# Second attention of a four-stage gated block: the product Wq Wk^T is formed once on the chip, and scores are taken against the context itself

**Trace summary.** One profiled execution on the slowest core, in us unless ns is written; L12 is line 12 of the kernel. 1 busy time (PEld: TensorE's weight loads), 2 busy tenths in 40 slices (PEclk: granted clock), 3 DMA queues, 4 the chain that ended last, 5 costly groups with the idle time before them and its releaser, 6 DMA issues. The chain is left out here.

```text
span 1027.5 us, 25098 instructions
## 1 busy us (share of the span) xinstructions
PE 930.1 (91%) x7074; PEld 762.7 (74%) x7074; DVE 768.7 (75%) x2574; ACT 748.8 (73%) x2136; POOL 524.5 (51%) x992
## 2 busy tenths in 40 slices
PE   4999999999999999999999699997999966677775
PEld 3888888888888888888888555546999965344443
DVE  3788888888888888888888645536666684989984
ACT  4788878888888888888888565554555524799996
POOL 3544444445444544444443422364444492788885
PEclk9999999999999999999999889998999988999999
DMA  8100000000000000012000000001111000000001
GB/s 215 38 2 22 21 20 0 20 20 20 0 20 20 20 0 20 20 54 89 0 1 2 22 1 0 1 1 31 32 31 31 21 1 1 11 31 20 31 31 42
DMA packets 26539, 24.78 MB, mean 24 GB/s; under 512 B 5248, under 2 KB 25856, under 8 KB 26496
## 3 DMA queue, kind: packets, MB, share of 16 engines
q1 hardware_dynamic: 26208, 24.26, 8.0%
q10 hardware_dynamic: 288, 0.00, 0.0%
HBM read 20.06 MB, written 4.19 MB: 24 GB/s over the span
## 5 line engine op out<-in xcount | busy, mean ns | idle before, releaser
L375 POOL TENSOR_SCALAR probs<-probs,rowinv 128x128 f32<-128x128 f32 x256 | 96.0, 375 | 290.0 <-DVE rowinv L553 290.0
L678 PE MATMUL bank<-kH,q_st 128*128 128x256 f32 x512 | 148.9, 312 | 3.5 <-DVE q_st L534 2.4
L440 ACT ACTIVATE q_st<-bank 64x256 fp32r<-64x256 f32 x256 | 96.5, 377 | 56.9 <-PE bank L664 53.4
L679 PE MATMUL bank<-kL,q_st 128*128 128x256 f32 x512 | 133.8, 283 | 0.0
L449 ACT ACTIVATE probs<-probs,negmax 128x256 f32<-128x256 f32 x256 | 127.8, 499 | 0.0
L688 PE MATMUL bank<-ident,probs 128*128 128x128 f32 x768 | 126.0, 273 | 1.0 <-DVE probsT L557 0.7
L534 DVE SCALAR_TENSOR_TENSOR q_st<-bank,q_st 64x256 fp32r<-64x256 f32 x256 | 108.1, 422 | 25.1 <-ACT q_st L440 15.6
L376 POOL TENSOR_SCALAR probs<-probs,rowinv 128x256 f32<-128x256 f32 x256 | 123.4, 482 | 0.0
L701 PE MATMUL bank<-probsT,v_sb 128*64 128x256 f32 (+1 forms) x1024 | 111.5, 338 | 1.5 <-DVE oL L512 1.5
L547 DVE CUSTOM_DVE_ANT_0 probs<-bank,mask 128x256 f32<-128x256 f32 x256 | 107.5, 420 | 0.0
L678 PEld LDWEIGHTS bank<-kH,q_st 128*128 128x128 f32 x512 | 97.8, 191 | 5.8 <-DVE q_st L534 3.4
(11 more groups left out here) (234 smaller groups left out, 2768.9 us busy)
## 6 DMA issues: line engine op xcount, KB each, us to landing
x_all<-in_x_dram SPq DMA_DIRECT2D x16, 256.0 KB, 2.8
ctx_sb<-in_ctx_dram SPq DMA_DIRECT2D x16, 256.0 KB, 3.0
ctx<-in_ctx_dram SPq DMA_DIRECT2D x16, 256.0 KB, 2.7
out_dram<-x_all SPq DMA_DIRECT2D x16, 256.0 KB, 2.2
raw<-in_L_xattn_W_q_dram SPq DMA_DIRECT2D x1, 1024.0 KB, 8.2
raw<-in_L_xattn_W_o_dram SPq DMA_DIRECT2D x1, 1024.0 KB, 11.3
raw<-in_L_ffn_w_gate_dram SPq DMA_DIRECT2D x1, 1024.0 KB, 7.5
raw<-in_L_ffn_w_up_dram SPq DMA_DIRECT2D x1, 1024.0 KB, 10.2
```

The source lines that it names most:

```text
L440: act.activation(q_st[rows, p % 2, h, :], q_bank[rows, 0:SEQ], ACT.Copy, scale=DK ** -0.5).then_inc(q_high, 1)
L678: pe.matmul(ps, qt, kH[:, par, :], start=True, stop=False)
L679: i = pe.matmul(ps, qt, kL[:, par, :], start=False, stop=True)
```

**Starting point.**

| what | value |
|---|---|
| time, median of 3 (lowest to highest) | 1030.05 us (1029.66 to 1030.25) |
| span of the profiled execution | 1027.5 us |
| busy in the span: PE, DVE, ACT, POOL | 930.1, 768.7, 748.8, 524.5 us |
| first operation of the second attention (L204, ACT) | at 697.51 us |
| 721.2 to 790.0 us, eight steps (68.8 us): busy PE, DVE, ACT, POOL | 68.80, 46.34, 36.92, 32.58 us |
| granted TensorE clock there, share of full speed | 1.00 |
| twelve key matmuls of a step (L1092, wk3): first start to last start | 791.64 to 793.01 us |

**Reference program.**

```python
def _L1_xattn_ref(q_in, k_v, Wq, bq, Wk, bk, Wv, bv):   # q_in: layer norm of x, k_v: the context
    q = q_in @ Wq + bq
    k = k_v @ Wk + bk
    v = k_v @ Wv + bv
    sim = jnp.einsum('bid,bjd->bij', q, k) * 256 ** (-0.5)
    attn = jax.nn.softmax(sim, axis=-1)
    return jnp.einsum('bij,bjd->bid', attn, v)
x = x + jnp.tanh(g_xattn[1]) * _L1_xattn_ref(_layernorm(x), ctx, Wq, bq, Wk, bk, Wv, bv)
```

**Change tried.** At the start of the second stage the kernel turns Wq and Wk, multiplies Wq Wk^T in fp32 (`fold_weights`), and takes from the biases a vector on the query side (`keyT` = Wk bq), a row vector (`rowW` = Wq bk) and a constant (`rowC` = bq bk). The split of the product and of Wv moves there too, from the start of the third stage. In the third stage keys are no longer projected: scores are (xn Wqk + keyT) times the context. The term that belongs to the key bias, one number for each query row (`au`), is computed by DVE from `mxn` and `rowW` and carried into the exponent's bias. Scores alternate between two banks.

```diff
+                def turn_weights():
+                    for w, done in ((0, w3_in[0]), (1, w3_in[1])):
+                        pe.wait_ge(done, 16)
+                        for j in range(KD):
+                            for m in range(KD):
+                                i = pe.transpose(y_bank[w][:, j * D + m * P:j * D + (m + 1) * P],
+                                                 w3R[w][:, m, j * P:(j + 1) * P], ident[:, :])
+                        i.then_inc(u_T, 1)
+
+                def fold_weights():
+                    pe.wait_ge(u_qT, 1)
+                    pe.wait_ge(u_kT, 2)
+                    for m in range(KD):
+                        for j in range(KD):
+                            i = pe.matmul(qq_bank[:, m * D:(m + 1) * D], wqT[:, j, m * P:(m + 1) * P], wkT[:, j, :],
+                                          start=(j == 0), stop=(j == KD - 1))
+                    i.then_inc(u_mm, 1)
...
                         if f == 7 and inside(c0, k + 1, NC):
                             down1(c0 + k + 1)
+                            if isinstance(c0, int) and c0 + k == -1:
+                                fold_weights()
...
                     if isinstance(c0, int) and c0 + k == -1:
+                        act.wait_ge(u_mm, 1)
+                        act.activation(flat(wqkH), qq_bank[:, :], ACT.Copy).then_inc(u_high, 1)
+                        high_part(act, THIRD)
                         magnitudes(act, 2, ternary[2])
...
@@ POOL, batch_normalise
             pool.wait_ge(a_xT, nth(b))
+            pool.wait_ge(a_u, nth(TB * b))
             pool.sem_inc(pool_goes, 1)
             pool.tensor_tensor(mxn[:, :, :], mxc[:, :, :], mrs[:, :].unsqueeze(2).to_broadcast([P, TB, D]),
...
@@ ACT, third stage
                     if inside(b0, k + 1, NB):
-                        act.wait_ge(a_k, nth(b + 2))
+                        act.wait_ge(a_q, nth(b + 2))
                         for m in range(KD):
-                            act.activation(akH[:, m, :], k_b[:, m * SEQ:(m + 1) * SEQ], ACT.Identity, bias=bkT[:, m:m + 1]).then_inc(a_kH, 1)
+                            act.activation(aqH[:, m, :], q_b[:, m * SEQ:(m + 1) * SEQ], ACT.Identity, bias=keyT[:, m:m + 1]).then_inc(a_qH, 1)
...
@@ DVE, third stage
                         low(acL[:, par, :, :], halves(cT_b), acH[:, par, :, :], a_cTL)
-                    if isinstance(b0, int) and b0 + k == -2:
-                        for i in range(THIRD, len(splits)):
-                            low_part(dve, i)
+                        dve.wait_ge(m_xn, nth(b + 3))
+                        dve.wait_ge(a_u, nth(TB * (b + 2)))
+                        for t in range(TB):
+                            dve.scalar_tensor_tensor(out=adot[:, t, :], in0=mxn[:, t, :], scalar=1.0, in1=rowW[:, :], op0=ALU.mult,
+                                                     op1=ALU.mult, accum_out=au[:, par, t:t + 1]).then_inc(a_u, 1)
                     if inside(b0, k + 1, NB):
-                        low_biased(KD * (b + 1), a_kH, akL, k_b, bkT, akH, a_kL)
-                        low_biased(KD * (b + 1), a_qH, aqL, q_b, bqT, aqH, a_qL)
+                        low_biased(KD * (b + 1), a_qH, aqL, q_b, keyT, aqH, a_qL)
...
                         dve.wait_ge(a_s, nth(b + 2))
-                        dve.tensor_reduce(aneg[:, :], halves(s_b), AXX, ALU.max, negate=True).then_inc(a_max, 1)
-                        dve.wait_ge(a_max, nth(b + 2))
-                        dve.tensor_scalar(abias[:, :], aneg[:, :], SCALE, None, ALU.mult).then_inc(a_bias, 1)
+                        dve.tensor_reduce(aneg[:, :], halves(s_bank3[1 - par]), AXX, ALU.max, negate=True).then_inc(a_max, 1)
+                        dve.wait_ge(a_u, nth(TB * (b + 2)))
+                        dve.tensor_scalar(au[:, 1 - par, :], au[:, 1 - par, :], rowC[:, 0:1], None, ALU.add).then_inc(a_max, 1)
+                        dve.wait_ge(a_max, nth(3 * (b + 1) + 2))
+                        dve.tensor_tensor(anm[:, :], aneg[:, :], au[:, 1 - par, :], ALU.subtract).then_inc(a_max, 1)
+                        dve.wait_ge(a_max, nth(3 * (b + 2)))
+                        dve.tensor_tensor(abias[:, :], anm[:, :], au[:, 1 - par, :], ALU.add).then_inc(a_bias, 1)
+                        dve.wait_ge(a_bias, nth(2 * (b + 1) + 1))
+                        dve.tensor_scalar(abias[:, :], abias[:, :], SCALE, None, ALU.mult).then_inc(a_bias, 1)
                         dve.wait_ge(a_exp, nth(TB * (b + 2)))
                         dve.wait_ge(a_res, nth(TB * (b + 1)))
                         dve.reciprocal(ainv[:, :], asum[:, :]).then_inc(a_inv, 1)
...
@@ PE, third stage
                     if inside(b0, k + 1, NB):
-                        pe.wait_ge(a_cTL, nth(b + 2))
-                        pe.wait_ge(a_kL, nth(KD * (b + 1)))
-                        if isinstance(b0, int) and b0 + k == -1:
-                            pe.wait_ge(w_low, len(splits) - 1)
-                        rows(k_b, w3[1], acH[:, nxt, :, :], acL[:, nxt, :, :], a_k)
+                        pe.wait_ge(a_xTL, nth(b + 2))
+                        pe.wait_ge(a_qL, nth(KD * (b + 1)))
+                        rows(q_b, (wqkH, wqkL), axH[:, nxt, :, :], axL[:, nxt, :, :], a_q)
...
                     if inside(b0, k + 1, NB):
-                        pe.wait_ge(a_xTL, nth(b + 2))
-                        pe.wait_ge(a_qL, nth(KD * (b + 1)))
-                        rows(q_b, w3[0], axH[:, nxt, :, :], axL[:, nxt, :, :], a_q)
+                        pe.wait_ge(a_cTL, nth(b + 2))
                         pe.wait_ge(a_vb, nth(b + 1))
-                        by_token(v_b, acH[:, nxt, :, :], acL[:, nxt, :, :], w3[2][0], w3[2][1], a_v)
+                        if isinstance(b0, int) and b0 + k == -1:
+                            pe.wait_ge(w_low, len(splits) - 1)
+                        by_token(v_b, acH[:, nxt, :, :], acL[:, nxt, :, :], wv3H, wv3L, a_v)
...
                     if inside(b0, k + 1, NB):
-                        pe.wait_ge(a_kL, nth(KD * (b + 2)))
                         pe.wait_ge(a_qL, nth(KD * (b + 2)))
-                        pe.wait_ge(a_exp, nth(TB * (b + 1)))
-                        by_token(s_b, aqH, aqL, akH, akL, a_s)
+                        pe.wait_ge(a_exp, nth(TB * b))
+                        by_token(s_bank3[nxt], aqH, aqL, acH[:, nxt, :, :], acL[:, nxt, :, :], a_s)
```

More of the change, by code:

```diff
@@ L87, in flamingo @@
         gb2 = sb("gb2", [P, D])
-        w3 = [tuple(sb(n + part, [P, KD, D], F32R) for part in "HL") for n in ("wq3", "wk3", "wv3")]
+        wqkH, wqkL = (sb(n, [P, KD, D], F32R) for n in ("wqkH", "wqkL"))
+        wv3H, wv3L = (sb(n, [P, KD, D], F32R) for n in ("wv3H", "wv3L"))
         bqT, bkT = sb("bqT", [P, KD]), sb("bkT", [P, KD])
+        keyT = sb("keyT", [P, KD])
+        rowW, rowC = sb("rowW", [P, D]), sb("rowC", [P, 1])
         gbv = sb("gbv", [P, D])
@@ L96, in flamingo @@
         biases_scaled = sem("biases_scaled")
+        u_T, u_qT, u_kT, u_mm, u_vec, u_high, u_low, u_vecs = (sem(n) for n in (
+            "u_T", "u_qT", "u_kT", "u_mm", "u_vec", "u_high", "u_low", "u_vecs"))
         const_done, const_bf16 = sem("const_done"), sem("const_bf16")
@@ L197, in flamingo @@
                   (V2R[:, :], V2H[:, :], V2L[:, :], w2_in[2], 32)] + [
-                  (flat(w3R[i]), flat(w3[i][0]), flat(w3[i][1]), w3_in[i], 16) for i in range(3)]
+                  (flat(w3R[2]), flat(wv3H), flat(wv3L), w3_in[2], 16)]
         WKV, WQ, WO, SECOND, THIRD = 0, 1, 2, 3, 6
@@ L236, in flamingo @@
         a_xT, a_xTH, a_xTL, a_cT, a_cTH, a_cTL = (counted(n) for n in ("a_xT", "a_xTH", "a_xTL", "a_cT", "a_cTH", "a_cTL"))
-        a_k, a_kH, a_kL, a_q, a_qH, a_qL, a_v, a_vb = (counted(n) for n in ("a_k", "a_kH", "a_kL", "a_q", "a_qH", "a_qL", "a_v", "a_vb"))
+        a_q, a_qH, a_qL, a_v, a_vb, a_u = (counted(n) for n in ("a_q", "a_qH", "a_qL", "a_v", "a_vb", "a_u"))
         a_s, a_max, a_bias, a_exp, a_inv, a_pT, a_pTs, a_o, a_res = (counted(n) for n in (
@@ L768, in flamingo @@
         fqH, fqL = (sb(n, [P, CH], F32R, p2) for n in ("fqH", "fqL"))
+        wqT, wkT = (sb(n, [P, KD, D], F32, p2) for n in ("wqT", "wkT"))
+        bkB = sb("bkB", [P, KD, P], F32, p2)
         x_bank, p_bank, h_bank, qq_bank, y_bank = bank[0:2], bank[2], bank[3:5], bank[5], bank[6:8]
@@ L838, in step @@
                             dve.tensor_tensor(fxL[:, j, :], x_bank[j][:, :], fxH[:, j, :].bitcast(F32), ALU.subtract).then_inc(f_xTL, 1)
+                        if isinstance(c, int) and c == 0:
+                            dve.wait_ge(u_T, 2)
+                            dve.tensor_copy(flat(wkT), y_bank[1][:, :]).then_inc(u_kT, 1)
+                            for j in range(KD):
+                                i = dve.tensor_copy(bkB[:, j, :], bkT[:, j:j + 1].to_broadcast([P, P]))
+                            i.then_inc(u_kT, 1)
                         dve.wait_ge(f_pH, nth(c + 1))
@@ L842, in step @@
```

(51 more changed lines are left out.)

**Estimate beforehand.** DVE's chain was to bound the step once TensorE's work shrank: 1.1 us more in each of 13 steps, +14 us; with the edges (+2.5, -3, -1 us) about +13 us, so 1043 us, range 1029 to 1052.

**Outcome.** The edit cost 1.9% of the run time.

The changed kernel took 1049.63 us (median of 4, 1048.90 to 1050.22) against 1029.86 us of the kernel before in the same session: a ratio of 1.0194, 95% interval 1.018 to 1.0208, or 19.8 us slower. The profiled execution has a span of 1047.1 us, 19.6 us over that of before, and a mean granted TensorE clock of 0.974 (0.979 before).

The account below looks back on a forecast made before the run.

Parts of the forecast that it names:

- TensorE bounds the step, and DVE's list takes it over once TensorE is 1.5 us shorter: Second attention's step: TensorE busy throughout 8.69 us; dropping keys takes about 1.5 us of matmuls, then DVE's chain bounds it.
- The 0.4 us of slack: Steady step before the change: query low parts ended only some 0.4 us before the score matmuls began.
- The dot products cancel against the key low parts that go: DVE's chain in each step: two key low parts (0.87 us) go, two dot products of the same shape come.
- Three more small operations add 0.6 us to a step: DVE's chain before the exponentials: three more dependent small operations of about 0.2 us each, 0.6 us.
- Dot products and POOL's centring (the next batch's tokens less their mean) collide, 0.9 us a step: Each step: DVE's dot products and POOL's centring both read SBUF alone and take turns, 0.9 us more.
- The step: about 9.8 us, 1.1 us over before, times 13: Steps of the second attention: about 8.9 us without slack, 9.8 us with the collision; over 13 steps +14 us.
- At the edges: second stage 2.5 us longer, third 3 us shorter at its start and 1 us shorter at its end: Outside the steps: preparing weights delays second stage about 2.5 us; third begins some 3 us shorter, ends 1 us shorter.

**Why the prediction was right, and where its sizes were off.**

The main cause of the measured loss is the row term that the change computes for the key bias, all of it on VectorE: two dot products and three more small operations in each step. With the term left out and the folded product, the two score banks and the new order kept, the kernel took 1015.86 us: 33.8 us less than the changed kernel's 1049.63 us and 13.2 us less than the kernel before in the same session. Folding the weights is a gain; the term turned it into a loss of 19.8 us.

The prediction said slower, 1043 us, within 1029 to 1052 us. Its mechanism for the steady steps holds; the end of the third stage it had wrong in sign. Its steps one by one:

- *TensorE bounds the step, and DVE's list takes it over once TensorE is 1.5 us shorter.* Right. In the changed kernel TensorE was busy 64.65 of 77.30 us over eight steps, and its score matmuls waited 13.9 us in twelve steps for the low part of the queries. The 0.4 us of slack in the kernel before was right as well.
- *The dot products cancel against the key low parts that go.* Nearly right. Undisturbed, two dot products took about 0.7 us of DVE's list (0.35 us from the start of one to that of the next). The key low parts that went took 0.78 us of it by the same measure, where the prediction took 0.87 us for both.
- *Three more small operations add 0.6 us to a step.* Mechanism right, size 0.5 us. With one small operation in place of the four the step fell from 9.55 to 9.02 us, and the kernel by 10.7 us to 1038.94 us, part of it near the end.
- *Dot products and POOL's centring (the next batch's tokens less their mean) collide, 0.9 us a step.* Right. The second dot product took 1.25 us where the first took 0.41 us. With POOL's centring held back until they are done both take 0.42 us, and the kernel took 1039.76 us, 9.9 us less: 6.1 us in twelve steady steps and 2.9 us in the last three. A steady step gained 0.56 us and not 0.84 us, as POOL's later addition then held one of DVE's small operations for 0.28 us.
- *The step: about 9.8 us, 1.1 us over before, times 13.* It was 9.55 us, with 9.98 us at two turns of the loop, over twelve steps: 11.2 us instead of 14. The thirteenth was one of the long ones at the end.
- *At the edges: second stage 2.5 us longer, third 3 us shorter at its start and 1 us shorter at its end.* This is the step that failed. The second stage grew by 3.3 us and the start of the third gave back 1.2 us; but the end of the third, from its last steady step on, grew by 6.7 us, where -1 us was taken. There POOL clips the quantised weights of the last stage, in three operations of 7.07 us that hold back DVE's multiplications and additions of even 128x2 numbers. Before, one such operation had to pass between the maximum and the exponentials; four had to pass now, and the step where the clips begin grew from 14.66 to 22.34 us. Where the first clip falls counts as well: with POOL's centring held back it began later in the row of four, which then passed within one clip, and that step took 15.42 us. Without the clips the changed kernel took 1031.86 us and the kernel before 1019.29 us: the clips cost the first 17.8 us and the second 9.9 us. The prediction had the mechanism, for the steady steps, and didn't ask where else POOL runs beside DVE, though in the kernel before an operation on 128x2 numbers already lasted 6.12 us.

Term by term the forecast of +13 us thus missed the measured +19.8 us by errors that partly cancel: about 3 us too much in the steady steps, against 7.7 us too little at the end, 1.8 us at the start of the third stage and 0.8 us in the second. With the steady steps sized as measured and the rest as it stood, the forecast would have been about 1040 us: that 1043 us came as near as it did is in part luck.

**What to carry to other kernels.**

Count what a change puts on every engine's own list, not only what it takes from the busiest: here a second chain, DVE's, ended only 0.4 us before TensorE needed it, and with that chain made longer the 1.5 us less of TensorE's work brought nothing. Before an operation with two SBUF inputs, or a small multiplication or addition from SBUF to SBUF, is added on DVE, look at what POOL runs at that moment in every phase of the loop, the last steps included; such an operation in a dependent row can be held by a long POOL operation, and all behind it with it. And ask whether a term is needed at all: one that is constant along the softmax's axis cancels.

**What was not expected of the hardware.**

- POOL's clip (maximum, then minimum, 128x2048 bf16 to bf16) took 7.07 us, while its 128x2048 multiply-and-add from f32 took 1.99 us and the one that writes bf16 1.90 us in the kernel before. Whether the operations, the type of the input or working in place makes the difference wasn't tried.
- How long a DVE operation is held depends on its form. Two-input subtractions or additions of 128x2 numbers that met a clip got through in the middle of it, 4.5 us after its start (issued at 845.37 us, through at 849.79 us, in a clip from 845.30 to 852.37 us; with POOL's centring held back, through at 838.13 us in a clip that began at 833.62 us), while the multiplication by a constant right behind them stayed until the clip ended (850.02 to 852.38 us). A dot product of 128x256 numbers with both inputs in SBUF likewise got through 4.8 us after a clip began (with the four small operations cut to one: 845.59 to 849.07 us, clip from 844.30 us). The reciprocal of 128x2 numbers took its usual 0.17 us within a clip. Why the clip lets one form in earlier than another wasn't settled.
- The maximum over 128x512 scores in PSUM took 0.69 us in all steps, beside POOL's work or not.
